# First projection of a two-layer perceiver: zero matmuls ahead of the first weights, tokens through ScalarE's queue, weights loaded and awaited by kind

## The diff under test

TensorE first runs 16 matmuls on a tile of zeros, and a few more between the first products (3, 3 and 2). ScalarE's queue issues the tokens, in four parts, and the identity. The six loads of a pair become three groups of two, each with its own semaphore and its own release: wqr and wkr when a of the pair two before is done, wkcq and wq when b and m are, wkv and wo when o is; a, b and o each await their own group. Product o of the first pair moves behind its b and m. VectorE scales the first half of the tokens ahead of the statistics of the second half.

```diff
-        loaded = [g.sem(f"p0_loaded{u}") for u in range(2)]
+        small, large, output = ([g.sem(f"p0_{n}_loaded{u}") for u in range(2)] for n in ("small", "large", "output"))
-        LOADS = 6
+        LOADS, X_PARTS, WARM = 2, 4, 16
...
         def _(pool):
             nc.gpsimd.memset(m.minus_half[:], -0.5).then_inc(g.fixed, 1)
-            pool.wait_ge(g.fixed, 1)
+            nc.gpsimd.memset(g.warm[:], 0.0).then_inc(g.fixed, 1)
+            pool.wait_ge(g.fixed, 2)
...
         def _(sp):
-            x_in = a["x"].rearrange("(t p) d -> p t d", p=P)
             for n in range(PAIRS):
                 u = n % 2
+                wait(sp, a_done, n - 1)
+                for dst, name in ((wqr, "l0_wqr"), (wkr, "l0_wkr")):
+                    sp.dma_start(dst[u][:], a[name][n]).then_inc(small[u], 16)
+                wait(sp, b_done, n - 1)
                 wait(sp, m_done, n - 1)
+                for dst, name in ((wkcq, "l0_wkcq"), (wq, "l0_wq")):
+                    sp.dma_start(dst[u][:], a[name][n]).then_inc(large[u], 16)
                 wait(sp, o_done, n - 1)
-                for dst, name in ((wqr, "l0_wqr"), (wkr, "l0_wkr"), (wkcq, "l0_wkcq"), (wq, "l0_wq"),
-                                  (wkv, "l0_wkv"), (wo, "l0_wo")):
-                    sp.dma_start(dst[u][:], a[name][n]).then_inc(loaded[u], 16)
-                if n == 0:
-                    for q in range(2):
-                        rows = slice(q * TH, (q + 1) * TH)
-                        sp.dma_start(m.x[:, rows, :], x_in[:, rows, :]).then_inc(x_loaded[q], 16)
-                    sp.dma_start(m.ident[:], a["ident"]).then_inc(ident_loaded, 16)
+                for dst, name in ((wkv, "l0_wkv"), (wo, "l0_wo")):
+                    sp.dma_start(dst[u][:], a[name][n]).then_inc(output[u], 16)
...
         def _(pe):
+            def warm(count):
+                pe.wait_ge(g.fixed, 2)
+                for _ in range(count):
+                    nc.tensor.matmul(g.bank[5][:], g.warm[:, 0:P], g.warm[:], start=True, stop=True)
             def multiply_a(n, u, trips):
-                pe.wait_ge(loaded[u], 16 * LOADS * trips)
+                pe.wait_ge(small[u], 16 * LOADS * trips)
...
             def multiply_o(n, u):
+                pe.wait_ge(output[u], 16 * LOADS * (n // 2 + 1))
...
             def multiply_b(n, u):
+                pe.wait_ge(large[u], 16 * LOADS * (n // 2 + 1))
...
+            warm(WARM)
             multiply_a(0, 0, 1)
+            warm(3)
+            multiply_b(0, 0)
+            warm(3)
+            multiply_m(0, 0)
             multiply_o(0, 0)
-            multiply_b(0, 0)
-            multiply_m(0, 0)
+            warm(2)
             pe.wait_ge(ident_loaded, 16)
...
         def _(act):
+            x_in = a["x"].rearrange("(t p) d -> p t d", p=P)
+            for q in range(X_PARTS):
+                rows = slice(q * TILES // X_PARTS, (q + 1) * TILES // X_PARTS)
+                act.dma_start(m.x[:, rows, :], x_in[:, rows, :]).then_inc(x_loaded[q // 2], 16)
+                if q == 1:
+                    act.dma_start(m.ident[:], a["ident"]).then_inc(ident_loaded, 16)
             keep_a(0)
-            keep_o(0)
             keep_b(0)
             keep_m(0, 0)
+            keep_o(0)
...
         def _(dve):
-            for q in range(2):
-                dve.wait_ge(x_loaded[q], 16)
-                ln.statistics(dve, q)
+            dve.wait_ge(x_loaded[0], 32)
+            ln.statistics(dve, 0)
             ln.scale(dve, 0)
+            dve.wait_ge(x_loaded[1], 32)
+            ln.statistics(dve, 1)
+            keep_m(0, 0)
             keep_o(0)
-            keep_m(0, 0)
             ln.scale(dve, 1)
...
+        g.warm = sb("warm", [P, 512], BF16)
```

## The computation

```python
def _layernorm(x, axis=-1, eps=1e-05):
    m = jnp.mean(x, axis=axis, keepdims=True)
    v = jnp.var(x, axis=axis, keepdims=True)
    return (x - m) / jnp.sqrt(v + eps)

def _L0_xattn_ref(hidden_q, kv_c, Wq, w_kc_q, w_kc_kv, W_qr, W_kr, Wo):
    ...
    q_hk = (hidden_q @ Wq.T).reshape(b, s, H, K)
    q_big = jnp.einsum('bshk,hkq->bshq', q_hk, w_kc_q)
    ...
    q_r = jnp.einsum('bshq,hqr->bhsr', q_big, W_qr)
    k_r = jnp.einsum('bld,hdr->bhlr', kv_rope, W_kr)
    scores = jnp.einsum('bhsr,bhlr->bhsl', q_r, k_r)
    attn = jax.nn.softmax(scores, axis=-1)
    ctx_c = jnp.einsum('bhsl,bld->bhsd', attn, kv_rope)
    ctx_lat = jnp.einsum('bhsd,hkd->bshk', ctx_c, w_kc_kv)
    out = ctx_lat.reshape(b, s, H * K) @ Wo.T
    return out

x = x + _L0_xattn_ref(_layernorm(x, axis=-1), ctx_512, L0_xattn_Wq, ...)
x = x + _L0_attn_ref(...)   # then the FFN, then layer 1 alike
```

## Baseline

| | us |
|---|---|
| median of 3 runs | 754.64 |
| lowest to highest | 752.98 to 756.94 |
| span of the profiled execution | 751.0 |
| TensorE busy | 674.7 (90%) |
| VectorE busy | 583.8 (78%) |
| ScalarE busy | 421.3 (56%) |
| GpSimd busy | 384.7 (51%) |

### Its profile

How to read it: one execution, slowest core, us unless ns; L and a number is a source line. 1 busy time by engine, 2 the same in 40 slices (tenths; PEclk the granted TensorE clock), 3 DMA queues, 4 the chain that set the end, 5 groups by cost and what they waited for, 6 DMA issues and landing times. The chain is left out here.

```text
span 751.0 us, 15752 instructions
## 1 busy us (share of the span) xinstructions
PE 674.7 (90%) x5490; PEld 456.4 (61%) x5490; DVE 583.8 (78%) x1142; ACT 421.3 (56%) x1324; POOL 384.7 (51%) x339
## 2 busy tenths in 40 slices
PE   5997899998666799999996999799999999999987
PEld 4665676687433454444344776467777777777754
DVE  4457889866889865765777898888888898789787
ACT  2466787754668412223347876256555565665575
POOL 1500665374245343443596554465666778677412
PEclk9999999999979789999999999999999999999999
DMA  6557000020000052510000000013332122121001
GB/s 192 144 149 271 1 2 2 8 93 1 0 2 1 7 162 59 208 49 2 22 22 0 3 1 2 21 48 117 117 101 63 45 62 56 53 60 28 2 1 58
DMA packets 33575, 41.97 MB, mean 56 GB/s; under 512 B 15072, under 2 KB 23264, under 8 KB 32608
## 3 DMA queue, kind: packets, MB, share of 16 engines
q1 hardware_dynamic: 33504, 41.06, 18.2%
HBM read 40.00 MB, written 1.05 MB: 55 GB/s over the span
## 5 line engine op out<-in xcount | busy, mean ns | idle before, releaser
L2397 POOL TENSOR_TENSOR ra_direct<-ra_direct,ra_crossed 128x512 f32<-128x512 f32 x64 | 81.1, 1268 | 73.0 <-DVE ra_crossed L2583 72.9
L2583 DVE SCALAR_TENSOR_TENSOR ra_crossed<-bank,ra_bias,ra_sin 64x512 f32<-64x512 f32 x128 | 96.0, 750 | 1.9
L1799 POOL TENSOR_TENSOR r_turned<-r_times_a,r_times_b 128x1024 f32<-128x1024 f32 x24 | 56.4, 2349 | 65.3 <-DVE r_times_b L2021 65.3
L782 POOL TENSOR_TENSOR c_probs<-c_probs,c_inverse 128x512 f32<-128x512 f32 x32 | 33.2, 1040 | 63.6 <-DVE c_inverse L809 63.6
L2532 ACT ACTIVATE ra_probs_t<-bank 64x256 f32<-64x256 f32 x64 | 24.2, 378 | 61.0 <-PE bank L2471 60.7
L2540 ACT ACTIVATE ra_probs<-ra_masked,ra_neg_max 128x64 f32<-128x64 f32 x128 | 42.9, 336 | 19.8 <-DVE ra_neg_max L2603 19.5
L746 ACT ACTIVATE c_probs<-bank,c_neg_max 128x128 f32<-128x128 f32 x128 | 45.5, 382 | 13.1 <-DVE c_neg_max L800 13.1
L2107 POOL TENSOR_TENSOR ra_w_lo<-ra_raw,ra_w_hi 128x768 f16<-128x768 f32 x32 | 52.7, 1646 | 0.0
L58 PE MATMUL bank<-xt_hi,ra_w_hi 128*128 128x512 f16 x128 | 49.3, 385 | 0.9 <-PEq L1743 0.9
L58 PE MATMUL bank<-xt_lo,ra_w_hi 128*128 128x512 f16 x128 | 49.0, 383 | 0.0
L58 PE MATMUL bank<-xt_hi,ra_w_lo 128*128 128x512 f16 x128 | 49.0, 383 | 0.0
(11 more groups left out here) (308 smaller groups left out, 2217.7 us busy)
## 6 DMA issues: line engine op xcount, KB each, us to landing
ra_raw<-l_attn_w_dram SPq DMA_DIRECT2D x32, 384.0 KB, 3.0
wq<-l_wq_dram SPq DMA_DIRECT2D x16, 256.0 KB, 2.8
wo<-l_wo_dram SPq DMA_DIRECT2D x16, 256.0 KB, 3.3
wkcq<-l_wkcq_dram SPq DMA_DIRECT2D x16, 192.0 KB, 3.1
ra_wo<-l_attn_wo_dram SPq DMA_DIRECT2D x1, 2048.0 KB, 10.3
wqr<-l_wqr_dram SPq DMA_DIRECT2D x16, 96.0 KB, 2.4
wkv<-l_wkv_dram SPq DMA_DIRECT2D x16, 64.0 KB, 2.9
x_res<-x_dram SPq DMA_DIRECT2D x2, 512.0 KB, 5.9
```

Of the source, the lines that this page charges most:

```text
L782: nc.gpsimd.tensor_tensor(out=probs[u][:, at, :], in0=probs[u][:, at, :], in1=inverse[u][:, at].unsqueeze(2).broadcast_to([P, HP, L]), op= ...
L1799: nc.gpsimd.tensor_tensor(out=turned[k % 3][:], in0=times_a[k % 2][:], in1=times_b[k % 2][:], op=ALU.add).then_inc(rotated, 1)
L2397: nc.gpsimd.tensor_tensor(out=direct[e][k][:], in0=direct[e][k][:], in1=crossed[k][:], op=ALU.add).then_inc(roped, 1)
L2583: ins = nc.vector.scalar_tensor_tensor(dst[out_lo:out_lo + rows].rearrange("p t (b s) -> p (t b) s", b=2), src[lo:lo + rows], bias[e][lo:l ...
```

## A guess before measuring

The prediction saw the head bound by transfers, then by TensorE at half rate; about 6 us there and 1.5 us of later waits for wo sum to about 7.5, so 754.64 becomes 747.0 us, range 743.5 to 752.0.

## Measured

The kernel now needs 1.2% less time.

The changed kernel takes 744.74 us (median; 741.63 to 747.39) against 753.81 of the kernel before (median of four; 754.64 ahead is that of the first three). The ratio is 0.9881, 95% interval 0.9854 to 0.9909, so 9.0 us less by the ratio (6.9 to 11.0). The profiled execution took 741.63 us, its span is 740.0 us (751.0 before).

What follows compares the result with a forecast made beforehand.

Steps and rivals of the forecast that it cites:

- the sum: Whole kernel: gains at the head and in later pairs, about 7.5 us together, so 754.64 becomes 747.
- the case that it made for a slower kernel: Head: clock stays low, 16 zeros end at 8, eight more add 3.4 us, weights land later; about 757 us, slower 0.05.
- Product a was put at 6.5 us: Head, first pair: product a starts at about 6.5 us instead of 7.56, once the zero matmuls end.
- The second half of the tokens: Head: it reaches VectorE at 9 to 9.5 us, about 2.3 earlier than 11.56, sharing transfer engines with the weights.
- The first projection was put at 15.7: Head, TensorE: the first projection starts at 15.7 us, 4.4 us earlier than 20.08.
- about 6 us were expected by the second half: Projection's second half: about 6 us gained, including about 1.2 from six full-rate passes and 0.4 from transposes.
- The waits of later pairs: Later pairs: product a no longer waits for wo, 1.07 and 0.76 us, of which 1.5 is counted.

## Review

### Why the prediction was right, and where its steps missed

The prediction was 747 us, in a range of 743.5 to 752, from an earlier first projection at TensorE's full rate and from waits for the last weights that go away. The kernel took 744.74 us (753.81 before). The direction and the size hold; two terms of the sum missed in opposite ways, and one effect stood only in the case that it made for a slower kernel.

The main cause: TensorE comes to the first projection without a long wait, and so at 2.4 GHz, and product a, the first product of each pair, no longer waits for wo, the last of six loads. The gain is read here at VectorE's first and last groups of low halves of the queries, which close the first projection's first half and the eight pairs. With the tokens issued early and the weights loaded and awaited by kind, but no zero matmuls and VectorE's old order, TensorE was at half rate and the first group starts at 23.42 us (24.13 before); with the zero matmuls added at 19.98; with VectorE's new order too, which is the change, at 18.66. So, added in this order, of the 5.47 us at the head 0.71 come from early tokens and loads by kind at half rate, 3.44 from full rate, 1.32 from the order on VectorE. The rest of the pairs takes 46.40 us instead of 48.78, another 2.38, as product a waits for wo no more (1.07, 0.33 and 0.76 us in three later pairs before). These 7.85 us by the end of the pairs lie inside the interval of the whole gain, 6.9 to 11.0. The parts need each other: with the loads and waits by kind alone undone the median rose by 9.5 us (to 754.21), with the tokens issued late again by 3.5 (748.24), without the zeros by 2.5 (747.28), with VectorE's old order by nothing (744.75).

Step by step:

- Product a was put at 6.5 us, once the zeros end. It started at 7.67: the 16 zeros took 6.41 us, nearly all of them at half rate (in three other executions with the same zeros ahead of it product a started at 6.47, 6.74 and 7.73). This cost next to nothing, since the first projection needs VectorE's low halves, done only at 15.84, and it started at 15.92.
- The second half of the tokens was put at 9 to 9.5 us. In the profiled execution of the changed kernel its last part landed at about 8.9, and VectorE takes it at 10.02 without a wait. In three other executions that issue the tokens in the same way VectorE waited for it until 10.38, 10.62 and 11.14, so the size of this step varies by 2 us.
- The first projection was put at 15.7 and came at 15.92; about 6 us were expected by the second half, 5.47 came.
- The waits of later pairs were put at 1.5 us and gave 2.38. With the half microsecond too many at the head this makes 7.85 us by the end of the pairs where the sum had 7.5: the two misses offset each other, and so far the closeness is luck.
- What the sum left out is the worth of the waits by kind at the head; that the weights land later beside the tokens stood only in the prediction's case for a slower kernel. With all six loads awaited together again, and everything else changed, wo released product a at 12.24 us instead of 7.56, with the tokens' 1 MB, and the second pair's loads issued earlier, under way beside it. TensorE stood still for 4.84 us, fell to half rate, and the time was 754.21 us. Early tokens, zeros and VectorE's order together are thus no gain without the waits by kind, which keep the early tokens from stopping TensorE. The Trainium skill, page "DMA: Bandwidth & Descriptors", section "Issuing engines are not separate DMA queues", says that transfers issued by different engines run on the same DMA engines and interleave; the later landing of wo agrees.
- The sum took it for granted that zeros give full rate, and at the head it held only where TensorE then had work. In the kernel before with the zeros alone, product a ran at full rate (0.89 us), TensorE waited 1.93 us for scaled tokens, and the passes were at half rate again, 0.43 us apart: 750.59 us. With the tokens issued late as before and all else changed, half rate followed a wait of 2.32 us: 748.24 us. The Trainium skill, page "TensorE: Matmul & The Clock Gate", section "What's actually happening", says that the throttled state is the default and activity releases it; the traces agree, as product a took 0.89 us behind the zeros and 1.54 without them. A wait does not cost the rate every time: every kernel has one of 2.8 us just behind the pairs, and the granted clock then read 0.50 in seven of the eight profiled executions and stayed at 1.00 in one.

What stays open: how often the clock rises without zeros. Without them and with VectorE's new order it had risen by 14.89 us; without them and with the old order it had not by 19.37. Each is one profiled execution: the zeros were worth 1.29 us by the end of the pairs in the one pair of kernels and 3.65 in the other, and 2.5 and 3.7 us by the medians. VectorE's order, 1.3 us in the rows with the zeros in place, doesn't show in the medians (744.74 with it, 744.75 without). And the profiled execution gained 3 us more behind the pairs than its first 400 us explain; four executions of the changed kernel differ by 5.7 us, and the cause isn't known. Rows of one execution and medians don't move one for one: with the tokens late the pairs end 5.75 us later than in the changed kernel and the median rises by 3.5; with the loads awaited together they end 3.5 us later than before, at the same median.

### What to carry to other kernels

Await each weight where it is first read, above all before a second queue is given a large transfer: here the last of a group of loads landed 4.7 us later when something went beside it, and the common wait then cost all that the other parts had gained. Warming matmuls paid here where the real work behind them came without long waits; look for the first wait behind them before counting on full rate. At the head of this kernel waits of 1.93 us and more were followed by half rate, while in the pairs waits of up to 1.07 us weren't. To see which rate TensorE has, read the spacing of equal matmuls at the head of the timeline, and price each part of a combined change with its partners in place and undone: here the zeros alone gained 3.1 us, and all parts but the loads by kind together gained nothing.

### What the runs showed that was not expected

The granted clock of the profile doesn't show the slow start. In the stretches of the kernel before (us, busy time and instructions of TensorE, its weight loads, VectorE, ScalarE and GpSimd, then granted clock, DMA share and GB/s) it is 1.00 from the start, though passes at 20.08 and 20.51 stand 0.43 us apart, which is 1.2 GHz:

```profile
0.00:12.00 12.00, 4.44 (x20) 3.42 (x20) 2.39 (x11) 2.04 (x3) 1.04 (x6) 1.00 0.79 210
12.00:22.00 10.00, 9.10 (x38) 7.22 (x38) 5.95 (x20) 2.51 (x6) 1.50 (x2) 1.00 0.73 187
```

In the changed kernel with its six loads issued and awaited together again the same stretches read:

```profile
0.00:12.00 12.00, 6.08 (x16) 2.09 (x16) 4.20 (x16) 1.28 (x1) 1.76 (x7) 0.91 0.81 222
12.00:22.00 10.00, 9.76 (x39) 7.04 (x40) 2.38 (x11) 1.43 (x4) 1.02 (x1) 0.50 0.10 29
```

Here the clock had risen under the zeros and fallen in the wait of 4.84 us, and 0.50 is 1.2 GHz: three zero matmuls of 512 columns take 1.46 us at 13.68, where they take 0.82 in the changed kernel. So in these traces the column tells of a fall after a rise, and not of the time before the first rise.
